# Attention branch added to x by ScalarE and GpSimd instead of VectorE, and weights ternarized in f16

## The diff under test

For pairs 0 to 14, VectorE no longer scales the projected output out of PSUM and adds it to x. ScalarE takes it out, scaled, into a new SBUF tile `branch` (for s = 0 right before it takes the high half of o of s = 1; for s = 1 after the next pair's first exponential), and GpSimd adds `branch` to x. VectorE keeps both adds of pair 15. Two small operations on the mean and the variance move from VectorE to GpSimd. The comparisons write f16 instead of f32, without the copies of the thresholds, and the 16 chunks are spread over pairs 4 to 14 in a fixed list; GpSimd's loop is unrolled.

```diff
+                wb = sb(run, "wb", [P, CW], f16)
+                branch = sb(run, "branch", [P, 2, D])
+                CHUNKS = (0, 0, 0, 0, 2, 1, 2, 1, 2, 1, 2, 1, 2, 1, 1, 0)
...
     # GpSimd
                         def rstd(i):
+                            pool.wait_ge(aseq, 2 * i + 2)
+                            pool.wait_ge(xn_ready, 2 * i)
+                            g.tensor_scalar(less_mean[:], mv[:, :, 0], -1.0, None, ALU.mult)
+                            g.tensor_scalar(ve[:], mv[:, :, 1], LN_EPS, X_SCALE ** -2, ALU.add, ALU.mult).then_inc(ve_ready, 1)
                             pool.wait_ge(ve_ready, i + 1)
...
+                        def add_branch(i, s):
+                            pool.wait_ge(x_done, 2 * i + s + 1)
+                            tile = xs[:, i, s, :]
+                            g.tensor_tensor(tile, tile, branch[:, s, :], ALU.add).then_inc(x_added, 1)
...
+                        def ternarize(c):
+                            w = c // 8
+                            pool.wait_ge(w_in[c % 2], 16 * (c // 2) + 16)
+                            g.tensor_scalar(wt[:, c, :], wc[c % 2][:], thr[:, 0, w:w + 1], None, ALU.is_gt)
+                            if c:
+                                pool.wait_ge(w_done, c)
+                            g.tensor_scalar(wb[:], wc[c % 2][:], thr[:, 1, w:w + 1], None, ALU.is_lt).then_inc(w_cmp, 1)
+                            pool.wait_ge(w_cmp, c + 1)
+                            g.tensor_tensor(wt[:, c, :], wt[:, c, :], wb[:], ALU.subtract).then_inc(w_done, 1)
...
+                        for i in range(NP):
+                            if i + AHEAD < NP:
+                                rstd(i + AHEAD)
+                            if i:
+                                add_branch(i - 1, 0)
+                                add_branch(i - 1, 1)
+                            if i == NP - 2:
+                                group_rstd(0)
+                            if i == PW:
+                                pool.wait_ge(thr_made, 1)
+                            for c in range(sum(CHUNKS[0:i]), sum(CHUNKS[0:i + 1])):
+                                ternarize(c)
+                        group_rstd(1)
...
     # ScalarE
+                        def o_out(i, s, first=False):
+                            act.wait_ge(o_prod, 2 * i + s + 1)
+                            if not first:
+                                act.wait_ge(x_added, 2 * i + s - 1)
+                            a.activation(branch[:, s, :], O_BANKS[s][:, :], ACT.Copy, scale=osc[:]).then_inc(x_done, 1)
...
                             exp(i, 0)
+                            if not first:
+                                o_out(i - 1, 1, second)
...
+                            if q_ahead:
+                                o_out(i, 0, first)
                             o_high(i, 1)
...
     # VectorE
-                            if not first:
-                                add_branch(i - 1, 1)
...
-                                norm_x(i + AHEAD, for_act=True)
+                                norm_x(i + AHEAD, for_pool=True)
...
                             if q_ahead:
-                                add_branch(i, 0)
                                 o_low(i, 1)
```

More of the change, by code:

```diff
@@ L95, in build @@
         thr = sb(keep, "thr", [P, 2, 2])
-        thr_c = sb(keep, "thr_c", [P, NCHUNK, 2])
         th = sb(keep, "th", [P, 2])
@@ L102, in build @@
         pad = sb(keep, "pad", [P, 1])
-        pool_pad = sb(keep, "pool_pad", [P, 1])
         xn = sb(keep, "xn", [P, 2, D])
@@ L126, in build, with norm_x @@
             "ln_seq", "ve_ready", "rs_ready", "xn_ready", "xt_product", "xt_hi", "xt_ready"))
-        def norm_x(i, for_act=False):
+        def norm_x(i, for_pool=False):
             for s in range(2):
@@ L137, in norm_x @@
             last.then_inc(aseq, 1)
+            if for_pool:
+                return
             nc.vector.wait_ge(aseq, 2 * i + 2)
-            if for_act:
-                nc.vector.tensor_scalar(less_mean[:], mv[:, :, 0], -1.0, None, ALU.mult)
             nc.vector.tensor_scalar(ve[:], mv[:, :, 1], LN_EPS, X_SCALE ** -2, ALU.add, ALU.mult).then_inc(ve_ready, 1)
@@ L573, in build @@
                 PW = 4
-                wa = sb(run, "wa", [P, CW])
-                wb = sb(run, "wb", [P, CW])
-                tc = sb(run, "tc", [P, 2])
+                wb = sb(run, "wb", [P, CW], f16)
+                branch = sb(run, "branch", [P, 2, D])
+                CHUNKS = (0, 0, 0, 0, 2, 1, 2, 1, 2, 1, 2, 1, 2, 1, 1, 0)
                 PT_BANKS = ((T0, T1, X0), (T1, X0, V0))
@@ L589, in build @@
                 (maxd, shifted,
-                 expd, pt_prod, pt_hi, pt_ready, pv_prod, rcp, normed, ot_prod, ot_hi, ot_ready, o_prod, x_done,
-                 wo_hi, wo_lo, abs_done, asum_done, g_prod, tseq, thr_made, w_cmp, w_done, t_cur, pr_zero) = (sem("a_" + n) for n in (
+                 expd, pt_prod, pt_hi, pt_ready, pv_prod, rcp, normed, ot_prod, ot_hi, ot_ready, o_prod, x_done, x_added,
+                 wo_hi, wo_lo, abs_done, asum_done, g_prod, tseq, thr_made, w_cmp, w_done, pr_zero) = (sem("a_" + n) for n in (
                     "maxima", "scores_shifted", "exp_done", "pt_product", "pt_hi", "pt_ready",
-                    "pv_product", "rcp_done", "o_normed", "ot_product", "ot_hi", "ot_ready", "o_product", "x_done",
-                    "wo_hi", "wo_lo", "abs_done", "abs_sums_added", "gamma_product", "threshold_seq", "thresholds_made", "w_compared", "w_done", "threshold_set", "pr_zeroed"))
+                    "pv_product", "rcp_done", "o_normed", "ot_product", "ot_hi", "ot_ready", "o_product", "x_done", "x_added",
+                    "wo_hi", "wo_lo", "abs_done", "abs_sums_added", "gamma_product", "threshold_seq", "thresholds_made", "w_compared", "w_done", "pr_zeroed"))
                 w_in, wf_in = ([sem(f"a_{n}{k}") for k in range(2)] for n in ("w_in", "wf_in"))
@@ L633, in _ @@
                         g = nc.gpsimd
-                        def carry_wait():
-                            g.tensor_tensor(pool_pad[:], neg_half[:, 0:1], neg_half[:, 1:2], ALU.mult)
                         def rstd(i):
+                            pool.wait_ge(aseq, 2 * i + 2)
+                            pool.wait_ge(xn_ready, 2 * i)
+                            g.tensor_scalar(less_mean[:], mv[:, :, 0], -1.0, None, ALU.mult)
+                            g.tensor_scalar(ve[:], mv[:, :, 1], LN_EPS, X_SCALE ** -2, ALU.add, ALU.mult).then_inc(ve_ready, 1)
                             pool.wait_ge(ve_ready, i + 1)
-                            pool.wait_ge(xn_ready, 2 * i)
                             g.tensor_tensor(rs[:], ve[:], neg_half[:, 0:2], ALU.pow).then_inc(rs_ready, 1)
@@ L644, in rstd, with group_rstd @@
                             g.tensor_tensor(shift[:], less_mean[:], rs[:], ALU.mult).then_inc(shift_ready, 1)
[L646 to L657, removed]
+                        def add_branch(i, s):
+                            pool.wait_ge(x_done, 2 * i + s + 1)
+                            tile = xs[:, i, s, :]
+                            g.tensor_tensor(tile, tile, branch[:, s, :], ALU.add).then_inc(x_added, 1)
+                        def group_rstd(n):
+                            pool.wait_ge(g_ve_ready, n + 1)
+                            g.tensor_tensor(g_rs[:], g_ve[:], neg_half[:, 0:GT], ALU.pow).then_inc(g_rs_ready, 1)
+                        def ternarize(c):
[7 more added lines that the diff above has]
+                            g.tensor_tensor(wt[:, c, :], wt[:, c, :], wb[:], ALU.subtract).then_inc(w_done, 1)
                         pool.wait_ge(wo_hi, 1)
@@ L825, in abs_sum, with one_pair @@
                                          accum_out=asum[:, 2 * i + k:2 * i + k + 1]).then_inc(abs_done, 1)
-                        def one_pair(i, q_ahead=True, x_ahead=True, sums=False, norm_ahead=True):
+                        def one_pair(i, q_ahead=True, x_ahead=True, sums=False, norm_ahead=True, first=False, second=False):
                             exp(i, 0)
+                            if not first:
+                                o_out(i - 1, 1, second)
                             if sums and i:
@@ L858, in _ @@
                         for i in range(PW):
-                            one_pair(i, sums=True)
+                            one_pair(i, sums=True, first=(i == 0), second=(i == 1))
                         with act.Fori(PW, NP - 3) as i:
@@ L926, in thresholds @@
                             dve.wait_ge(tseq, 2)
[L927 to L932, removed]
+                            v.tensor_scalar(thr[:, 0, :], thr[:, 1, :], -1.0, None, ALU.mult).then_inc(thr_made, 1)
                         def weight_pieces():
@@ L965, in one_pair @@
                                     dve.wait_ge(shift_ready, i)
-                                norm_x(i + AHEAD, for_act=True)
+                                norm_x(i + AHEAD, for_pool=True)
```

(3 more changed lines are left out.)

## The program it belongs to

```python
def _L0_xattn_ref(query, kv_source, w_q, w_k, w_v, w_o):      # 16 heads of 32, 77 context rows
    q, k, v = (query @ w_q.T), (kv_source @ w_k.T), (kv_source @ w_v.T)   # split into heads
    attn = softmax(einsum('bqhd,bkhd->bhqk', q, k) * scale)
    return einsum('bhqk,bkhd->bqhd', attn, v).reshape(B, T_q, D_MODEL) @ w_o.T

def _absmean_core(W):
    gamma = jnp.mean(jnp.abs(W)) + EPS
    Ws = W / gamma
    return jnp.sign(Ws) * jnp.minimum(jnp.round(jnp.abs(Ws)), 1.0)        # -1, 0 or 1

def _L0_ffn_ref(x, W_fc, ln_w, ln_b, W_proj):
    h = gelu(x @ absmean(W_fc).T)
    return layernorm(h, ln_w, ln_b) @ absmean(W_proj).T

x = x + tanh(g_xattn[0]) * _L0_xattn_ref(_layernorm(x), ctx, w_q, w_k, w_v, w_o)   # x is 2 x 2048 x 512
x = x + tanh(g_ffn[0]) * _L0_ffn_ref(_layernorm(x), W_fc, ln_w, ln_b, W_proj)
```

## Where the time went without the edit

| what | value |
|---|---|
| time, median of 3 runs (lowest to highest) | 825.64 us (825.31 to 825.94) |
| the profiled execution's own time | 824.75 us |
| its span in the profile | 823.0 us |
| busy, whole span: TensorE / VectorE / ScalarE / GpSimd | 96% / 84% / 54% / 29% |
| busy from 200 to 250 us (inside the attention) | TensorE 49.35, VectorE 43.78, ScalarE 23.05, GpSimd 44.72 us of 50 |
| granted TensorE clock, same stretch | 1.00 of full speed |

### Its profile

One profiled execution on the slowest core, in us unless ns is written; L12 is line 12 of the kernel. 1 busy time (PEld: TensorE's weight loads), 2 busy tenths in 40 slices (PEclk: granted clock), 3 DMA queues, 4 the chain that ended last, 5 costly groups with the idle time before them and its releaser, 6 DMA issues.

```text
span 823.0 us, 15832 instructions
## 1 busy us (share of the span) xinstructions
PE 789.3 (96%) x5856; PEld 459.9 (56%) x5856; DVE 688.8 (84%) x1245; ACT 442.4 (54%) x721; POOL 234.9 (29%) x202
## 2 busy tenths in 40 slices
PE   4889999999999999989999999999999999999996
PEld 4567777777777777644444444444444444444442
DVE  6798889888888889877959969879789699776765
ACT  2467665544455444444646655465466555553751
POOL 2320006999999800010301203003003030301100
PEclk9999999999999999999999999999999999999998
DMA  8056451111111000000110300301202103011011
GB/s 297 1 205 231 153 178 53 53 51 51 51 51 51 25 0 0 2 1 1 28 24 1 80 24 20 85 0 45 57 0 75 27 19 83 0 51 51 1 38 65
DMA packets 47011, 45.89 MB, mean 56 GB/s; under 512 B 32128, under 2 KB 32640, under 8 KB 46976
## 3 DMA queue, kind: packets, MB, share of 16 engines
q1 hardware_dynamic: 46976, 45.43, 17.7%
HBM read 29.69 MB, written 8.39 MB: 46 GB/s over the span
## 4 chain that ended last, share of the span: by engine, by line
issue 48%; POOL 6%; DVE 0%; POOLq 0%
POOL xs L1116 6%; DVE t L1304 0%; POOL grs L1125 0%; POOLq L1066 0%; POOLq L1116 0%; DVE t L1328 0%; POOL g_rs L1109 0%; POOL t L1104 0%; POOLq L1127 0%; POOL t L1099 0%; POOLq L1114 0%; DVE gr L1308 0%; POOLq L1124 0%; POOL t L1102 0%; POOLq L600 0%
## 5 line engine op out<-in xcount | busy, mean ns | idle before, releaser
L1152 PE MATMUL R<-wt,gw 128*128 128x512 f16 x1024 | 236.7, 379 | 0.0
L1222 ACT ACTIVATE gf<-Z 128x512 f32<-128x512 f32 x128 | 75.6, 590 | 177.7 <-PE Z L1141 177.7
L1152 PEld LDWEIGHTS R<-wt,gw 128*128 128x128 f16 x1024 | 99.5, 98 | 119.5 <-issue 0.8
L1266 DVE SCALAR_TENSOR_TENSOR gw<-gf,wsc,gw 128x512 f16<-128x512 f32 x128 | 103.1, 805 | 51.1 <-ACT gw L1228 51.0
L1141 PE MATMUL Z<-g_xt,wt 128*128 128x512 f16 x512 | 117.9, 379 | 1.1 <-PEq L600 1.1
L1141 PE MATMUL Z<-g_xt_odd,wt 128*128 128x512 f16 x512 | 117.7, 379 | 0.0
L1228 ACT ACTIVATE gw<-gf,wsc 128x512 f16<-128x512 f32 x128 | 92.4, 722 | 4.4
L221 PE MATMUL psum<-xt,wq 128*128 128x256 f16 x768 | 91.4, 273 | 1.7 <-DVE pr L1005 1.6
L722 PE MATMUL psum<-wo,ot 128*128 128x512 f16 x384 | 88.3, 379 | 4.3 <-DVE ot L905 4.3
L1141 PEld LDWEIGHTS Z<-g_xt,wt 128*128 128x128 f16 x512 | 49.9, 98 | 62.0 <-issue 2.0
L1141 PEld LDWEIGHTS Z<-g_xt_odd,wt 128*128 128x128 f16 x512 | 50.1, 98 | 60.4
(11 more groups left out here) (150 smaller groups left out, 1087.6 us busy)
## 6 DMA issues: line engine op xcount, KB each, us to landing
xs<-x SPq DMA_DIRECT2D x16, 512.0 KB, 5.6
wt<-w_ffn SPq DMA_DIRECT2D x8, 1024.0 KB, 5.5
wc<-w_ffn SPq DMA_DIRECT2D x16, 512.0 KB, 3.3
out<-ob SPq DMA_DIRECT2D x28, 256.0 KB, 2.1
wt<-wk_t SPq DMA_DIRECT2D x1, 1024.0 KB, 6.5
wt<-wq_t SPq DMA_DIRECT2D x1, 1024.0 KB, 8.7
wt<-wv_t SPq DMA_DIRECT2D x1, 1024.0 KB, 11.6
wt<-wo_t SPq DMA_DIRECT2D x1, 1024.0 KB, 13.2
```

Source lines behind the costliest of these rows:

```text
L1152: last = mm(R[tt][:, :], gw[:, a, h, tt * P:(tt + 1) * P], wpr[:, h, :], start=(h == 0 and a == 0), stop=(h == HB - 1 and a == 1))
L1222: a_.activation(gf[:, h % GR], Z[h % NZ][:, :], ACT.Gelu, scale=1.0 / X_SCALE).then_inc(gelu_done, 1)
L1266: v.scalar_tensor_tensor(gw[:, 1, h, :], gf[:, h % GR], wsc[:, h:h + 1], gw[:, 0, h, :], ALU.mult, ALU.subtract).then_inc(gw_ready, 1)
```

## A guess before measuring

TensorE was taken to bound the attention, its pair repeating every 19.74 us. A delay of 0.2 to 0.3 us over 15 pairs loses 3.0 to 4.5 us, a few tenths may return: 828.8 us, range 825.6 to 831.2.

## Measured

About level: a run takes 0.23% more time than it did.

The changed kernel takes 827.48 us (median of 14 runs, 825.93 to 829.10) against 825.63 us for the kernel before on the same chip (14 runs, 824.52 to 827.12): ratio 1.0023, 95% interval 1.0015 to 1.0031, so it is slower by 1.85 us. The profiled execution took 827.36 us, with a span of 825.7 us.

A forecast was written before the change was run, and what follows sets the result against it.

The forecast's parts named there:

- the forecast's line of 0.2%: Whole kernel: chances 0.14 for faster by over 0.2%, 0.24 for within 0.2%, 0.62 for slower by over 0.2%.
- The relief of VectorE: In each pair VectorE loses two adds of 0.75 us and two small operations, some 1.8 us; claimed worth nothing.
- The other way that the forecast allowed for: Hidden TensorE gaps from VectorE's order, 0.2 us a pair after the new delay: 822.6 us; faster by over 0.2%: 0.14.
- The few tenths that the forecast expected back in pairs 4 and 15: With GpSimd's adds and two-chunk pairs expected to fit, a few tenths of a us may come back in these pairs.
- The chain and its price: Before the second output projection, ScalarE's new operation delays the high half, then low half and TensorE, by 0.2 to 0.3 us.
- Over the 15 pairs that have it: The delay of 0.2 to 0.3 us a pair was counted in 15 pairs, 3.0 to 4.5 us lost.
- GpSimd fits: GpSimd's adds and two-chunk pairs should fit, since a pair's add is needed only near the end of the next.

## Looking back

### Why the prediction was right, and where it was off

**The main cause.** The change makes one ScalarE operation, the scaled taking out of the projected branch of s = 0, stand right ahead of the high half of o of s = 1. TensorE waits for that high half and the low half made from it near the end of each of pairs 0 to 13. The wait grew from 0.21 to 0.43 us in the nine pairs of ScalarE's loop (pairs 4 to 12) and to 0.35 us in five others (0 to 3 and 13): 2.7 us. The forecast was 828.8 us, 3.2 us above the kernel before; the changed kernel took 827.48 us, 1.85 us above it, and the interval of the ratio (1.0015 to 1.0031) lies on both sides of the forecast's line of 0.2%. With the two operations in the other order, and all else of the change kept, the wait was 0.21 us again and the kernel took 824.53 us against 825.36 for the kernel before (ratio 0.9992, 0.9983 to 1.0001), while the change as it stands has the ratio 1.0023 (1.0015 to 1.0031). With the taking out alone added to the kernel before, the wait grew to 0.35 us in twelve pairs without any of GpSimd's new work.

**The relief of VectorE is worth nothing in the pairs: right.** VectorE is busy 200.26 instead of 222.37 us between 50 and 300 us, yet with the loss undone the loop's pairs last what they did before (224.46 - 204.72 = 19.74 us from one second output projection to the next). The forecast read this from one line: after its add of s = 0 VectorE still waited 0.19 us for ScalarE. Having less to do ahead of such a wait gained nothing here. The other way that the forecast allowed for, that TensorE has hidden gaps of VectorE's making and that closing them is worth 0.2 us a pair, is out with the same 19.74 us. The few tenths that the forecast expected back in pairs 4 and 15 came in pair 15 alone: it is 0.18 us shorter in the changed kernel, while the stretch into pair 4 is 15.28 us in both (124.75 to 140.03 before, 125.43 to 140.71 after).

**The chain and its price: right in kind, a little too dear.** The prediction put the high half 0.2 to 0.3 us later: the taking out would start when VectorE's add used to start, and ScalarE's next operation about 0.5 to 0.6 us behind it. The spacing was 0.59 us. The start was earlier than forecast, 0.04 us after the modelled end of the projection outside the loop (123.43 to 123.47) and 0.12 us in it (203.36 to 203.48), where VectorE's add had needed 0.17 us. So the pairs lost 0.14 and 0.22 us. The 0.08 us between the two is a register operation for the second wait, which ScalarE's queue executes in the loop's pairs right ahead of the taking out, 0.08 us before it starts. The Trainium skill, page "ScalarE: Activation LUTs", section "What ACT_TABLE_LOAD costs", says that an operation with immediate scale and bias takes 186 ns plus 0.833 ns an element, that a pointer operand adds some 93 ns, and that neighbours overlap by about 93 ns; by it the taking out of 512 elements would take about 0.71 us and hold the next one for 0.61 (an estimate from that page). The trace agrees: 0.69 and 0.59 us.

**"Over the 15 pairs that have it": off by one.** In pair 14 the scores of both halves of the last pair come before the projection, so TensorE has work while the two halves are made, and no wait shows (the last scores start at 345.33, the projection at 345.73). With 14 pairs, five of them at 0.14 us, the sum is 2.7 us and not 3.0 to 4.5.

**GpSimd fits: right.** It keeps up with its 16 chunks, its 1.27 us adds and its small operations, and no wait of the other engines in the pairs was put down to its adds. A rival would have been contention for SBUF. The Trainium skill, page "GPSIMD Engine Reference", section "1. Specifications", says that GpSimd shares its SBUF interfaces with VectorE and that they contend when VectorE reads two inputs from SBUF or uses a two-port mode. VectorE's operations kept their length here (the low half of o 686 ns before and 685 after, the batch statistics 680 and 678), so the trace shows no such cost; but no operation of VectorE in these pairs of the changed kernel reads two large inputs from SBUF. With the taking out alone added to the kernel before, VectorE's add of `branch` does. Seven of these adds ran while GpSimd was idle and took 0.67 to 0.69 us; seven ran while it was comparing and took 0.71 to 0.73 us; one more, in pair 4, ran while it was comparing and took 1.28 us. So that run shows a cost of some 0.03 us beside a comparison, and one far larger whose cause is not shown.

**What stays open.** The stretch from the first to the last output projection grew by 2.50 us and the timed medians by 1.85 us. The interval (1.2 to 2.6 us, the ratio less one times 825.63) holds both. The two profiled executions themselves are 2.61 us apart (827.36 and 824.75), close to the 2.50 us; the one of the kernel before was 0.9 us below the median of its 14 runs. The setup ahead of the first output projection lasted from 60.83 to 61.75 us in the five traces, so it alone can move an execution by 0.9 us; whether the 0.6 us between the two numbers lies there is not shown.

### What to carry to other kernels

When work moves from a full engine to an idle one, look at the spot in the idle engine's own list where it lands: ScalarE had 3.50 us of idle time at the end of each pair, but the new operation became ready 0.4 us before one on the critical chain and was put ahead of it. Put the operation that the bounding engine waits for first, and the one that only frees a buffer behind it; here two lines decide between 0.23% slower and the time of before. And ask what a relieved engine does just before the operation that the bounding engine waits for: where it already waits for a third engine there, as VectorE did for 0.19 us, the relief was worth nothing in this kernel.

### What the runs showed of the hardware

What ScalarE's queue executes right ahead of an operation shows in the time. The taking out has two waits, for the projected output, which comes late, and for GpSimd's earlier add, which has long been met. With the late one named first, the operation started 0.20 us after TensorE's next block of matmuls did, and nothing of the queue stood right ahead of it. With the early one first, a semaphore instruction of 17 ns for the late wait stood there, and the operation started 0.26 us after. In a loop, with the late one first, a register operation of 35 ns for the second wait's value stood there, and it was 0.28 us. So these short instructions cost 0.06 and 0.08 us, and on a chain that TensorE waits for they return in every pair that has them: 9 x 0.08 = 0.7 us of the changed kernel's 2.7.

On GpSimd, comparing 128 x 1024 f32 values took 2.85 us whether it wrote f32 (before) or f16 (after); the subtraction of the two results went from 2.37 us in f32 to 2.13 us in f16. An add of 128 x 512 f32 values took 1.27 us there, and 0.67 to 0.73 us on VectorE in 14 of the 15 pairs of the run with the taking out alone.
